# Attention scores for the maxima as four 64x64 tiles of two heads

### What does this kernel compute?

```python
q = qkv[:, :, 0].transpose(0, 2, 1, 3)     # b, 16 heads, 512, 8
k = qkv[:, :, 1].transpose(0, 2, 1, 3)
v = qkv[:, :, 2].transpose(0, 2, 1, 3)
attn = jnp.einsum('bhnd,bhmd->bhnm', q, k) * (1.0 / np.sqrt(DK))
attn = jax.nn.softmax(attn, axis=-1)
y = jnp.einsum('bhnm,bhmd->bhnd', attn, v)
```

### What does the change do?

`scores(b, g, m, u)` now takes two heads and one block of 128 queries: head 2*(m//2) on rows 0 to 63 of `q_st` and `k_st`, the next head on rows 64 to 127 of two new tensors, `q_odd` and `k_odd`. Each of the four matmuls takes 64 rows, 64 queries and 512 keys, on its own 64x64 part of the array. Of the nine products of parts the maxima use eight; the order of q's parts in the scratch tensor changes. Each group has six more loads, and a load of `q_odd` or `k_odd` isn't doubled by batch. The reduces keep their number and size.

```diff
@@ -20,6 +20,8 @@
 NP = 3
 KS = NP * NP * DK
 KR = 2 * NP - 1
+Q_PART = (0, 2, 1, 0, 2)
+KH = 64
 HG = 4
 KM = KS + HG * NP
 NG = AH // HG
@@ -264,9 +266,9 @@
                 def store_part(n, part, done):
                     sp.wait_ge(done, 2 * b + 1)
                     sp.sem_inc(passed_sp, 1)
-                    sp.dma_start(q_d[n], part[:, 0]).then_inc(qk_out, 16)
-                    if n + NP < KR:
-                        sp.dma_start(q_d[n + NP], part[:, 0]).then_inc(qk_out, 16)
+                    for a in range(KR):
+                        if Q_PART[a] == n:
+                            sp.dma_start(q_d[a], part[:, 0]).then_inc(qk_out, 16)
                     sp.wait_ge(done, 2 * b + 2)
                     sp.sem_inc(passed_sp, 1)
                     sp.dma_start(k_d[n], part[:, 1]).then_inc(qk_out, 16)
@@ -696,6 +698,8 @@
         zero16 = sb("zero16", [P, J * HG])
         q_st = sb("q_st", [P, 2, AH, T], BF16)
         k_st = sb("k_st", [P, 2, AH, T], BF16)
+        q_odd = sb("q_odd", [P, NG, HG // 2, T], BF16)
+        k_odd = sb("k_odd", [P, NG, HG // 2, T], BF16)
         own_head = sb("own_head", [HG * NP, HG])
         own_row = sb("own_row", [HG * NP, HG, T], BF16)
         v_tok = sb("v_tok2", [P, 2, T])
@@ -792,6 +797,8 @@
         def _(sp):
             q_d = d["q"].rearrange("b a (c i) t -> b (a c) (i t)", i=AH)
             k_d = d["k"].rearrange("b a (c i) t -> b (a c) (i t)", i=AH)
+            q_i = d["q"].rearrange("b a (c i) t -> b (a c) i t", i=AH)
+            k_i = d["k"].rearrange("b a (c i) t -> b (a c) i t", i=AH)
             R = NP * DK
 
             def load(b, p, g):
@@ -802,6 +809,14 @@
                                  q_d[bass.ds(b, 1), DK * n:DK * n + R, cols].rearrange("o r c -> (o r) c")).then_inc(qk_in[g], 16)
                     sp.dma_start(k_st[R * n:R * n + R, p].rearrange("p i t -> p (i t)")[:, cols],
                                  k_d[bass.ds(b, 1), :, cols].rearrange("o r c -> (o r) c")).then_inc(qk_in[g], 16)
+                for n in range(NP):
+                    rows_n = min(R, KH - R * n)
+                    odd = slice(KH + R * n, KH + R * n + rows_n)
+                    heads = slice(HG * g + 1, HG * g + HG, 2)
+                    sp.dma_start(q_odd[odd, g], q_i[bass.ds(b, 1), DK * n:DK * n + rows_n, heads].rearrange("o r i t -> (o r) i t")
+                                 ).then_inc(qk_in[g], 16)
+                    sp.dma_start(k_odd[odd, g], k_i[bass.ds(b, 1), 0:rows_n, heads].rearrange("o r i t -> (o r) i t")
+                                 ).then_inc(qk_in[g], 16)
 
             def load_v(b, p):
                 sp.dma_start(v_tok[:, p], d["v"][bass.ds(b, 1)].rearrange("o p n -> (o p) n")
@@ -863,16 +878,26 @@
 
         @block.tensor
         def _(pe):
-            def scores(b, g, i, u, p, r):
-
-                n = 2 * HG * NG * b + 2 * HG * g + 2 * i + u
-                if i == 0 and u == 0:
-                    pe.wait_ge(qk_in[g], 16 * 2 * NP * (b + 1))
+            def scores(b, g, m, u, p, r):
+
+                n = 2 * HG * NG * b + 2 * HG * g + 2 * m + u
+                if m == 0 and u == 0:
+                    pe.wait_ge(qk_in[g], 16 * 4 * NP * (b + 1))
                 if not (isinstance(n, int) and n < 2):
                     pe.wait_ge(s_max, n - 1)
-                for j in (2 * u, 2 * u + 1):
-                    mm = pe.matmul(s_ps[u][:, j % 2], q_st[0:KS, p, HG * g + i, j * P:(j + 1) * P],
-                                   k_st[0:KS, p, HG * g + i], start=True, stop=True)
+                    pe.sem_inc(passed_pe, 1)
+                j = 2 * (m % 2) + u
+                for a in range(2):
+                    for c in range(2):
+                        lo = j * P + KH * c
+                        if a == 0:
+                            of_q = q_st[0:KH, p, HG * g + 2 * (m // 2), lo:lo + KH]
+                            of_k = k_st[0:KH, p, HG * g + 2 * (m // 2)]
+                        else:
+                            of_q = q_odd[KH:2 * KH, g, m // 2, lo:lo + KH]
+                            of_k = k_odd[KH:2 * KH, g, m // 2]
+                        mm = pe.matmul(s_ps[u][KH * c:KH * c + KH, a], of_q, of_k, start=True, stop=True,
+                                       tile_position=(KH * a, KH * c))
                 mm.then_inc(s_mm, 1)
 
             def scores_t(b, g, m, i, p):
@@ -1049,13 +1074,14 @@
             v.wait_ge(own_in, 16)
             v.tensor_copy(own_row[:], own_head[:].unsqueeze(2).broadcast_to([HG * NP, HG, T])).then_inc(set_dve, 1)
 
-            def maxima(b, g, i):
+            def maxima(b, g, m):
                 for u in range(2):
-                    n = 2 * HG * NG * b + 2 * HG * g + 2 * i + u
+                    n = 2 * HG * NG * b + 2 * HG * g + 2 * m + u
                     v.wait_ge(s_mm, n + 1)
-                    if i == 0 and u == 0 and not (isinstance(n, int) and n < 4 * HG):
+                    if m == 0 and u == 0 and not (isinstance(n, int) and n < 4 * HG):
                         v.wait_ge(mx_parts, 4 * (NG * b + g - 1))
-                    v.tensor_reduce(neg_max[:, g % 2, 2 * u:2 * u + 2, i], s_ps[u][:], AX_X, ALU.max, negate=True
+                    heads = slice(2 * (m // 2), 2 * (m // 2) + 2)
+                    v.tensor_reduce(neg_max[:, g % 2, 2 * (m % 2) + u, heads], s_ps[u][:], AX_X, ALU.max, negate=True
                                     ).then_inc(s_max, 1)
 
             def normalise(b, g):
```

More of the change, by code:

```diff
@@ L760, in attention_phase @@
         log_done = sem("log_done")
+        passed_pe = keep["passed"]["pe"]
         passed_dve = keep["passed"]["dve"]
@@ L1549, in program @@
             "ident_bf": sb("ident_bf", [P, P], BF16),
-            "passed": {e: sem(f"passed_{e}") for e in ("sp", "dve", "pool")},
+            "passed": {e: sem(f"passed_{e}") for e in ("sp", "pe", "dve", "pool")},
         }
```

### What did one profiled run look like?

One profiled execution on the slowest core, in us unless ns is written; L12 is line 12 of the kernel. 1 busy time (PEld: TensorE's weight loads), 2 busy tenths in 40 slices (PEclk: granted clock), 3 DMA queues, 4 the chain that ended last, 5 costly groups with the idle time before them and its releaser, 6 DMA issues. The chain is left out here.

```text
span 930.3 us, 16226 instructions
## 1 busy us (share of the span) xinstructions
PE 802.6 (86%) x4589; PEld 403.6 (43%) x4590; DVE 593.3 (64%) x1161; ACT 458.7 (49%) x835; POOL 222.7 (24%) x322
## 2 busy tenths in 40 slices
PE   5989999999955599999999999999999952688881
PEld 5455565556633023333333333333333322677771
DVE  2353856676553677887877878787878328444442
ACT  2212224331313057877777777777777830333330
POOL 0112322232221100020111101020111011488873
PEclk9987999997957579999999999999999985799996
DMA  4520044323512652212221323123220100555540
GB/s 164 164 87 16 30 148 147 112 81 101 147 39 77 158 142 68 56 47 71 68 78 32 85 55 81 39 63 78 62 64 21 28 20 3 156 170 163 155 126 23
DMA packets 53296, 79.65 MB, mean 86 GB/s; under 512 B 9888, under 2 KB 32928, under 8 KB 52224
## 3 DMA queue, kind: packets, MB, share of 16 engines
q1 hardware_dynamic: 50048, 71.23, 27.5%
q0 software_dynamic: 3200, 7.87, 3.1%
HBM read 57.58 MB, written 17.43 MB: 81 GB/s over the span
## 5 line engine op out<-in xcount | busy, mean ns | idle before, releaser
L1058 DVE TENSOR_REDUCE neg_max<-s_ps 128x2 f32<-128x1024 f32 x256 | 308.4, 1223 | 78.6 <-PE s_ps L874 76.3
L1003 ACT ACTIVATE p_t<-t_ps 128x512 f32<-128x512 f32 x512 | 293.9, 595 | 94.5 <-PE t_ps L883 78.0
L883 PE MATMUL t_ps<-q_st,k_st 84*128 84x512 bf16 x512 | 196.7, 387 | 7.5 <-ACT p_t L1003 5.2
L874 PE MATMUL s_ps<-k_st,q_st 72*128 72x512 bf16 x512 | 160.6, 397 | 14.5 <-DMA k_st<-scratch_k 12.2
L894 PE MATMUL pv_ps<-p_t,v_st 128*32 128x512 f32 x1024 | 137.3, 608 | 1.3 <-ACT p_t L1003 1.0
L883 PEld LDWEIGHTS t_ps<-q_st,k_st 84*128 84x128 bf16 x512 | 49.4, 98 | 176.6 <-ACT p_t L1003 141.9
L1152 POOL TENSOR_TENSOR max_part<-neg_max,zero 128x16 bf16<-128x16 f32 x32 | 7.3, 229 | 357.5 <-DVE neg_max L1058 357.5
L305 PE MATMUL bank_a<-xt,w_tap 128*128 (+2 forms) x192 | 91.3, 636 | 0.0
L874 PEld LDWEIGHTS s_ps<-k_st,q_st 72*128 72x128 bf16 x512 | 48.4, 100 | 57.4 <-DVE neg_max L1058 16.0
L305 PEld LDWEIGHTS bank_a<-xt,w_tap 128*128 128x128 f32 x192 | 38.9, 207 | 46.4 <-issue 46.3
L1379 ACT ACTIVATE x_t<-xt_ps,ln_b,ln_w 128x128 f32<-128x128 f32 x40 | 18.3, 457 | 75.2 <-PE xt_ps L1349 75.2
(11 more groups left out here) (183 smaller groups left out, 978.2 us busy)
## 6 DMA issues: line engine op xcount, KB each, us to landing
w_k<-in_w SPq DMA_DIRECT2D x40, 256.0 KB, 2.7
q_st<-scratch_q SPq DMA_DIRECT2D x96, 96.0 KB
k_st<-scratch_k SPq DMA_DIRECT2D x96, 96.0 KB
decay_bc<-scratch_decay SPq DMA_DIRECT2D x8, 1024.0 KB, 5.6
scratch_q<-part SPq DMA_DIRECT2D x40, 128.0 KB, 1.7
cum_bc<-scratch_cum SPq DMA_DIRECT2D x16, 256.0 KB, 6.8
scratch_k<-part SPq DMA_DIRECT2D x24, 128.0 KB, 1.7
xt<-in_xt SPq DMA_DIRECT2D x8, 256.0 KB, 5.6
```

Source lines behind the costliest of these rows:

```text
L874: mm = pe.matmul(s_ps[u][:, j % 2], q_st[0:KS, p, HG * g + i, j * P:(j + 1) * P], k_st[0:KS, p, HG * g + i], start=True, stop=True)
L883: pe.matmul(t_ps[i % 2][:], k_st[0:KM, p, HG * g + i, m * P:(m + 1) * P], q_st[0:KM, p, HG * g + i], start=True, stop=True).then_inc(st_mm, 1)
L1003: act.activation(p_t[:, (HG * m + i) % NPT], t_ps[i % 2][:], ACT.Exp, scale=SCALE).then_inc(exp_done, 1)
L1058: v.tensor_reduce(neg_max[:, g % 2, 2 * u:2 * u + 2, i], s_ps[u][:], AX_X, ALU.max, negate=True).then_inc(s_max, 1)
```

### How long did it take before?

| | |
|---|---|
| median of 3 runs (lowest, highest) | 937.4 us (936.12, 939.09) |
| profiled execution: time, span | 932.6 us, 930.3 us |
| PE, DVE, ACT, POOL busy in the span | 86%, 64%, 49%, 24% |
| `neg_max` reduces of VectorE | 256, 1223 ns each |
| `p_t` exps of ScalarE | 512, 595 ns each |
| `s_ps`, `t_ps`, `pv_ps` records of TensorE | 512, 512, 1024 |
| from 370 to 700 us: granted clock | 1.00 |

### What was expected?

TensorE and ScalarE limit each other in attention, TensorE alone in about 96 of 128 quarters; 9.6 us, 1.6 us and 1 us of loads sum to about +12 us, taken as +9 because part may hide: 946 us, range 922 to 966.

### Faster or slower?

The kernel now needs 1.1% more time.

| | before | after |
|---|---|---|
| median (lowest, highest) of 6 runs | 938.04 us (936.12, 940.22) | 948.75 us (944.12, 959.96) |
| ratio, 95% interval | | 1.0112 (1.0074 to 1.0151) |
| profiled execution: time, span | 932.6, 930.3 us | 959.96, 957.8 us |
| TensorE's granted clock, mean | 0.91 | 0.897 |

The change makes the kernel slower by 10.7 us. The two profiled executions lie 27.5 us apart: after's is the longest of its runs, a slow one, and before's is shorter than its median. So the traces tell where time goes, and the medians how much it is on the whole. What after's trace shows in the middle of attention, traces of other kernels further down show too.

A forecast was written before the change was run, and what follows sets the result against it.

The forecast's parts named there:

- the slot for the maxima: Attention, maxima matmuls on TensorE: 0.48 us, 0.05 more; two in 96 quarters 9.6 us, one in 32 plain quarters 1.6 us.
- changing the tiling: Around the maxima matmuls on TensorE: 0.10 us over a stream, plus about 0.12 as seen in the values' matmuls.
- The 0.05: In the tiled maxima matmuls: weight loads of twice the columns add perhaps 0.05 us.
- The plain quarter's bound: Attention, a key block without misc matmuls: 3.05 us cycle through 2.33 us of exps, the t_ps matmul and 1.00 us of values.
- The loads: At the start of attention: the extra loads delay the first group by an estimated 1 us.

### Why the time came out as predicted, and the reasons didn't

The prediction said 946 us (922 to 966), slower; measured were 948.75 against 938.04. The number held, most of its reasons did not: it put 11 of its 12 us on the slot for the maxima, TensorE's time between two other matmuls, and that term was mis-sized. That 9 us were forecast and 10.7 measured is luck, as nearly all of the measured time comes from terms that the sum didn't have or had too small.

- **The main cause of the measured outcome** is not the time of the tiled matmuls. It is two side effects: TensorE's loop body, with two matmuls more in each slot, has become so long that TensorE stops at each jump back while code is brought in, and runs at half clock for a while behind the stop; and the first batch has more to load. In the profiled executions the attention stage grew by 18.9 us: 11.6 in the two batches with a jump back, 5.95 at the start, 1.3 in all the rest. With TensorE's loop written out the two batches fell from 119.6 to 110.3 us; with the old matmuls split in two, to the same number of instructions and with neither tiles nor loads, they took 117.3 us, against 107.9 before; with the new loads alone the start took 49.2 us, against 41.9. In times, the split matmuls alone made the kernel slower by a ratio of 1.0171 (1.0115 to 1.0226) and the loads alone by 1.0117 (1.0030 to 1.0204). With TensorE's loop written out the changed kernel stood at 1.0071 (1.0034 to 1.0109) of the kernel before, where it is 1.0112 (1.0074 to 1.0151) with the loop, so that gain isn't clear of noise.
- **The slot.** The prediction took the time of the two matmuls as 0.43 us and of the tiles as 0.48: a stream of 0.215, 0.10 and 0.12 for changing the tiling, and 0.05 for longer weight loads. The first three hold: 0.44 was measured, and with the tiles sent twice the slot grew by one stream, 0.21 us. The 0.05 failed: the weight loads of the four tiles start within 0.01 us of each other and hide. Its reason, twice the columns, was wrong too: four loads of 64 columns are as many columns as the two of 128 before. With 0.01 and not 0.05 per slot the five plain batches cost 1.17 us, so this term is about 2 us in eight batches, not 11.
- The prediction held that changing the tiling costs time, and this was the right mechanism. The Trainium skill, "TensorEngine Tiling (Array Packing)", section Tiling Modes, states that changing the tiling mode drains TensorE; the trace agrees: 0.32 us from a full matmul to the tiles against 0.23 to another full one.
- **The plain quarter's bound.** The prediction had ScalarE's exps lead through it: 3.05 us before, 3.06 after. That holds.
- **The loads.** The prediction saw only the first group's, an estimated 1 us. That wait did grow by 2.3 us (5.6 to 7.9 after the stage opens). But the second group's loads come later too, and with them the first maxima rows and the first `t_ps` matmul: after 31.5 us and not 24.7. Loads for four groups, 0.83 MB more, are in front. In the five kernels with the new loads the start took 47.8 to 50.5 us, in the three without 41.6 to 41.9. I then took the issue of 24 more loads on one queue for the bound; with them moved to ScalarE's queue the start was 48.6 us, no shorter than the 47.8 with one queue, so the bytes, which move at 134 to 145 GB/s, are the better reading, though no run tests it by itself.
- **The code.** The prediction didn't count instructions. The TensorE matmul records went from 4589 to 5101, and its loop no longer seems to stay in place: from 500 to 700 us the kernel before has no transfer on q8, one of the two queues that bring in code, the changed one 16. By the Trainium skill, "Runtime: NRT & Kernel Launch", section Instruction fetch mechanics, a taken branch whose target is outside the window of code that is held forces a fetch before execution goes on. The trace agrees: stops of 3.23 and 2.69 us at the jumps, none with the loop written out, though q8 still had 12 transfers there. So it is the jump that makes the stop, and not the transfer alone. That the longer loop and its jump make the stops is shown by these runs; that TensorE waits for code in them is argued from q8's transfers, as no row names what ends a stop.
- **The clock.** The prediction had no term for it. After such a stop TensorE ran at half clock, 1.2 GHz, until 3.4 to 10 us after the stop's end: in the changed kernel until 517.5 after a stop that ended at 508.3. In that batch the half clock cost more than the stop itself: 59.96 us is 7.3 more than a plain batch, and the stop is 3.23 of it. With the matmuls split it lasted 3.6 us behind one stop and 9.7 behind the other, which is why the two batches took 57.20 and 60.07 us. The half clock doesn't need such a stop: with the loop written out it came once, for some 3.4 us, after a wait of 1.26 us, and that batch took 55.89 us where the other, with a wait of 1.31 us and full clock, took 54.42. In the kernel before, gaps of 1.31 and 1.35 us left the clock full. Why it fell in the one case only stays open.

Open: 18.9 us in the traces and 10.7 us in the medians don't meet. The median of the kernel before lies 5.4 us above its profiled execution, the changed one's 11.2 us below its own, and its Mamba stage was 8.5 us longer than before's; how long the half clock lasts in executions without a profile isn't known. So how the 10.7 us divide between start and stops is shown only for the profiled executions. The effects measured one by one, 1.7% and 1.2%, also add up to more than the 1.1% of the change.

### What carries over to other kernels?

Four 64x64 tiles between full-array matmuls gain nothing while the group in one tiling is only 0.2 us long: put several groups behind one change of tiling, or leave it. Count the instructions that a change adds to the body of a loop, and look at the instruction queues in the middle of the loop: a queue that was silent and now moves code is a reason to look for a stop at each jump back, which a loop written out doesn't have. And what is loaded in one block ahead of the first use delays the whole stage, by 6 us or more here, though in the steady state there is room for it.

### What did the runs show of the hardware?

- Going from full-array matmuls to one group of four 64x64 tiles and back takes 0.23 us beyond the stream of 0.21; the four tiles stream together (four more in the same slot added 0.21 us).
- TensorE stopped for 2.5 to 3.6 us at each jump back in the five kernels whose loop had grown (5101 matmul records or more, 10 stops), and at none in the two with 4589. Behind a stop it ran at 1.2 GHz until 3.4 to 10 us after the stop's end. Gaps of 1.31 and 1.35 us in the kernel before left the clock at 2.4 GHz, and one of 1.26 us in another kernel was followed by 1.2 GHz.
- Splitting matmuls of 512 columns into two of 256 costs nearly nothing in the plain batches (0.58 us in five), and yet the kernel became slower by 1.7% (1.0115 to 1.0226).
- The Mamba stage, nearly the same in all eight kernels, ended between 300.3 and 314.5 us in the eight profiled executions.
